# Gates in three parts, expert weights turned in three groups, other banks, and ones multiplied in the drain

**Trace summary.** The page is one execution under the profiler, slowest core; times in us unless marked ns, Lnnn a source line. Parts: engine busy times, 40 slices in busy tenths (PEclk is TensorE's granted clock), DMA queues, the critical chain, the costliest instruction groups (busy, mean ns, idle before and its releaser), DMA issues. The chain is left out here.

```text
span 932.7 us, 11436 instructions
## 1 busy us (share of the span) xinstructions
PE 837.7 (90%) x3910; PEld 527.6 (57%) x3910; DVE 585.4 (63%) x1017; ACT 331.4 (36%) x548; POOL 228.6 (25%) x290
## 2 busy tenths in 40 slices
PE   7889999999469999998999989987679899999986
PEld 5634444443258888887886346546545655565432
DVE  4667777773478999965555424475555666766552
ACT  2456666665132222233432232211232333433310
POOL 3444445530221222211220001013012222231221
PEclk9989999999779999999999999999799999999997
DMA  8784444400222222224223900002240011110000
GB/s 230 225 253 145 161 162 162 164 14 1 97 90 90 90 90 90 90 68 159 90 90 136 366 1 1 1 0 52 62 137 21 16 44 46 46 26 21 12 11 24
DMA packets 34166, 83.63 MB, mean 90 GB/s; under 512 B 7170, under 2 KB 13188, under 8 KB 31012
## 3 DMA queue, kind: packets, MB, share of 16 engines
q1 hardware_dynamic: 31216, 79.34, 25.9%
q10 hardware_dynamic: 2900, 3.66, 1.2%
HBM read 65.54 MB, written 2.10 MB: 73 GB/s over the span
## 5 line engine op out<-in xcount | busy, mean ns | idle before, releaser
L506 DVE TENSOR_REDUCE mx<-ps 128x4 f32<-128x512 f32 x128 | 84.3, 686 | 39.6 <-PE ps L355 38.9
L845 POOL TENSOR_TENSOR RW<-RW,RB 128x1024 f32<-128x1024 f32 (+1 forms) x28 | 53.8, 1922 | 187.4 <-DMA RB<-in_base 187.4
L455 ACT ACTIVATE PT<-ps 128x512 f32<-128x512 f32 x128 | 73.1, 597 | 48.7 <-PE ps L376 48.2
L1899 POOL TENSOR_TENSOR be_var<-be_mv,eps 128x1 f32<-128x1 f32 x40 | 7.7, 192 | 286.0 <-DVE be_mv L1795 269.4
L856 ACT ACTIVATE WH<-RB 128x1024 fp32r<-128x1024 f32 (+1 forms) x28 | 23.7, 846 | 144.1 <-DVE RB L862 105.4
L875 PE MATMUL ps<-XH,WH 128*128 128x512 f32 x224 | 69.6, 392 | 5.7 <-DVE WLO L865 5.7
L1654 ACT ACTIVATE PT<-ps 128x512 f32<-128x512 f32 x64 | 38.2, 597 | 99.8 <-PE ps L1488 99.1
L875 PE MATMUL ps<-XH,WLO 128*128 128x512 f32 x224 | 69.4, 391 | 0.0
L875 PE MATMUL ps<-XLO,WH 128*128 128x512 f32 x224 | 69.4, 391 | 0.0
L376 PE MATMUL ps<-Q,KB 128*128 128x512 f32 x128 | 65.1, 529 | 4.4 <-ACT Q L459 2.3
L355 PE MATMUL ps<-KB,Q 96*128 96x512 f32 x128 | 56.8, 458 | 11.9 <-DVE mx L506 8.8
(11 more groups left out here) (305 smaller groups left out, 1762.9 us busy)
## 6 DMA issues: line engine op xcount, KB each, us to landing
SW<-in_w SPq DMA_DIRECT2D x7, 1536.0 KB, 6.5
SB<-in_base SPq DMA_DIRECT2D x7, 1536.0 KB, 10.0
Q<-QH SPq DMA_DIRECT2D x120, 64.0 KB, 2.0
RW<-in_w SPq DMA_DIRECT2D x14, 512.0 KB, 3.6
RB<-in_base SPq DMA_DIRECT2D x14, 512.0 KB, 4.5
Q<-QL SPq DMA_DIRECT2D x60, 64.0 KB, 2.0
RW<-in_w SPq DMA_DIRECT2D x14, 256.0 KB, 2.8
RB<-in_base SPq DMA_DIRECT2D x14, 256.0 KB, 3.3
```

Source lines behind the costliest of these rows:

```text
L455: nc.scalar.activation(s.PT[:, j % DEPTH, :], ps[:, 2 + j % 2, :], ACT.Exp, scale=SCALE).then_inc(exp_done, 1)
L506: nc.vector.tensor_reduce(s.mx[:, q, g, 0:HL], ps[:, j % 2, :].rearrange("p (h k) -> p h k", h=HL), AX.X, ALU.max).then_inc(s_taken, 1)
L845: nc.gpsimd.tensor_tensor(part(s.RW, first, p), part(s.RW, first, p), part(s.RB, first, p), ALU.subtract).then_inc(diff_done, 1)
```

**Starting point.**

| what | value |
|---|---|
| PE busy | 837.7 us, 90% of the span |
| VectorE busy | 585.4 us, 63% |
| ScalarE busy | 331.4 us, 36% |
| 540 to 560 us: PE busy, granted clock | 18.23 of 20 us, 1.00 |
| 610 to 620 us | 7.57 of 10 us, 0.92 |
| 630 to 640 us | 7.75 of 10 us, 1.00 |
| 650 to 660 us | 4.21 of 10 us, 0.79 |
| 660 to 670 us | 8.04 of 10 us, 0.52 |
| 670 to 680 us | 7.16 of 10 us, 1.00 |
| 910 to 920 us | 5.51 of 10 us, 0.93 |
| 920 to 933 us | 7.87 of 13 us, 0.63 |

**Computes.**

```
x = x + L1_xattn(layernorm(x), ctx)     # softmax(Q K^T) times ctx, Q and K from 512x512 weights
x = x + L1_ffn(layernorm(x))            # main = x W^T; 8 experts, the top 2 of each token by gates:
                                        #   h = relu(layernorm(x gw1^T + gb1)); gates = h gw2^T + gb2
                                        #   w = softmax of the top 2, zero where an expert is over capacity
                                        #   out = main + ((x A) * w) B / 16
x = x + L2_xattn(layernorm(x), ctx, ctx)# 32 query heads in 8 groups of keys and values
x = x + L2_ffn(...)                     # dense, and a router over 4 active experts
x = x + L3_xattn(...); x = x + L3_ffn(...)
```

**Change tried.** The gates are computed in parts of 3, 3 and 2 blocks instead of 4 and 4, and their steps are spread over the turns 5 to 8 of the text loop. The expert weights are multiplied, turned and copied in groups of 2, 3 and 3 blocks instead of one by one. The text weights are turned ahead of the next layer's input. Keys, vectors, counts, expert products and bias scores sit in other banks. The queries of block 1, four expert products and the second vectors are put ahead of the turning of the score maxima. The small loads are issued first and their arithmetic goes ahead of the bias vectors. Two copies into KB go from VectorE to GpSimd. In the last three turns of the second loop TensorE also multiplies ones by ones into a bank that nobody reads.

```diff
-HALF_BATCH = NB // 2
+GATE_PARTS, LORA_PARTS = ((0, 3), (3, 6), (6, 8)), ((0, 2), (2, 5), (5, 8))
...
+    def pe_keep(pe, n):
+
+        for _ in range(n):
+            nc.tensor.matmul(ps[:, T_BANK, 0:P], s.ones[:, :], s.ones[:, :], start=True, stop=True)
...
     def pe_bias_scores(pe, h):
         pe.wait_ge(v_spread, 1)
-        pe.wait_ge(rp_taken, h)
         for c in range(DC):
-            last = nc.tensor.matmul(ps[32 * c:32 * c + 32, T_BANK, :], s.vrep[:, c, :], s.ctxT[:, c, 4 * h:4 * h + 4, :].rearrange("p b k -> p (b k)"), start=True, stop=True)
+            last = nc.tensor.matmul(ps[32 * c:32 * c + 32, (T_BANK, PV)[h], :], s.vrep[:, c, :], s.ctxT[:, c, 4 * h:4 * h + 4, :].rearrange("p b k -> p (b k)"), start=True, stop=True)
         last.then_inc(rp_ready, 1)
...
     def pe_counts(pe):
-        pe.wait_ge(g_gap, 2)
-        pe.wait_ge(rp_taken, 2)
-        for h in range(2):
-            last = nc.tensor.matmul(ps[:, T_BANK, 0:16], s.ones[:, :], s.gcount[:, h, :, :].rearrange("p k e -> p (k e)"), start=(h == 0), stop=(h == 1))
+        pe.wait_ge(g_gap, len(GATE_PARTS))
+        pe.wait_ge(xt_taken, TURN["A", 0])
+        for h in range(len(GATE_PARTS)):
+            last = nc.tensor.matmul(ps[:, XT, 0:16], s.ones[:, :], s.gcount[:, h, :, :].rearrange("p k e -> p (k e)"), start=(h == 0), stop=(h == len(GATE_PARTS) - 1))
         last.then_inc(g_all, 1)
 
-    def pe_lora_turn(pe, b):
-        pe.wait_ge(w_made, b + 1)
+    def pe_lora_turn(pe, n):
+        pe.wait_ge(w_made, n + 1)
+        pe.wait_ge(w_taken, n)
+        if n == 0:
+            pe.wait_ge(t_taken, NB)
+        for i, b in enumerate(range(*LORA_PARTS[n])):
+            last = nc.tensor.transpose(ps[:, SMALL, i * P:(i + 1) * P], s.tw[:, b, :], s.ident)
+        last.then_inc(w_turned, 1)
+
+    LORA_BANK = (DEN, PV, Y, DEN, Y, DEN, Y, DEN)
+
+    def pe_lora(pe, b):
+        for n, (lo, hi) in enumerate(LORA_PARTS):
+            if b == lo:
+                pe.wait_ge(w_taken, n + 1)
         if b == 0:
-            pe.wait_ge(kl_done, 1)
-        else:
-            pe.wait_ge(w_taken, b)
-        if b >= 4:
-            pe.wait_ge(max_rows, 1)
-        nc.tensor.transpose(ps[:, SMALL, 0:P], s.tw[:, b % 2, :], s.ident).then_inc(w_turned, 1)
-
-    def pe_lora(pe, b):
-        pe.wait_ge(w_taken, b + 1)
-        if b == 0:
-            pe.wait_ge(kl_done, 2)
+            pe.wait_ge(t_added, NB)
         elif b == 1:
-            pe.wait_ge(v_done, 2)
+            pe.wait_ge(ag_taken, NB)
+        elif b == 2:
+            pe.wait_ge(main_added, NB)
+        elif b == 3:
+            pe.wait_ge(w_added, 1)
         else:
             pe.wait_ge(w_added, b - 1)
-        nc.tensor.matmul(ps[:, (DEN, Y)[b % 2], :], s.twT[:, b % 2, :], s.lB1, start=True, stop=True).then_inc(w_ready, 1)
+        nc.tensor.matmul(ps[:, LORA_BANK[b], :], s.twT[:, b, :], s.lB1, start=True, stop=True).then_inc(w_ready, 1)
 
...
+        if (kind, b) == ("A", 0):
+            pe.wait_ge(w_made, 1)
...
     def pe_keys(pe, h):
+        pe.wait_ge(g_taken, 2 * DC)
+        for c in range(DC):
+            last = nc.tensor.matmul(ps[:, S_BANK + h, :], s.wk2[:, c, :], s.ctxT[:, c, 4 * h:4 * h + 4, :].rearrange("p b k -> p (b k)"), start=(c == 0), stop=(c == DC - 1))
+        last.then_inc(k_ready, 1)
+
+    def pe_vectors(pe, h, pair):
         if h == 0:
-            pe.wait_ge(t_taken, NB)
-        else:
-            pe.wait_ge(t_added, NB)
-        for c in range(DC):
-            last = nc.tensor.matmul(ps[:, SMALL - h, :], s.wk2[:, c, :], s.ctxT[:, c, 4 * h:4 * h + 4, :].rearrange("p b k -> p (b k)"), start=(c == 0), stop=(c == DC - 1))
-        last.then_inc(k_ready, 1)
-
-    def pe_vectors(pe, h):
-        pe.wait_ge(main_added, NB)
+            pe.wait_ge(rp_taken, 2)
         pe.wait_ge(v_done, h)
-        for b in range(4):
+        for b in (2 * pair, 2 * pair + 1):
             for c in range(DC):
-                last = nc.tensor.matmul(ps[:, Y, b * P:(b + 1) * P], s.ctxT[:, c, 4 * h + b, :], s.wv2[:, c, :], start=(c == 0), stop=(c == DC - 1))
-        last.then_inc(v_ready, 1)
+                last = nc.tensor.matmul(ps[:, T_BANK, b * P:(b + 1) * P], s.ctxT[:, c, 4 * h + b, :], s.wv2[:, c, :], start=(c == 0), stop=(c == DC - 1))
+        if pair:
+            last.then_inc(v_ready, 1)
 
     def pe_queries(pe, b):
         pe.wait_ge(xt_taken, TURN["A", b] + 1)
         if b == 0:
-            pe.wait_ge(ag_taken, NB)
+            pe.wait_ge(w_added, 2)
         elif b >= 3:
...
+    def act_prior(act):
+        act.wait_ge(step, 1)
+        nc.scalar.activation(s.ladj[:, 1, :], s.ladj[:, 0, :], ACT.Ln).then_inc(log_done, 1)
+
     def act_fold(act):
         for y in range(DC):
+            if y == DC - 1:
+                act_prior(act)
...
+    def act_gap(act):
+        act.wait_ge(g_gap, len(GATE_PARTS))
+        nc.scalar.activation(s.gsm[:, 9, :], s.gsm[:, 8, :], ACT.Exp).then_inc(g_exp, 1)
+
+    def act_lora(act, n):
+        lo, hi = LORA_PARTS[n]
+        act.wait_ge(w_turned, n + 1)
+        nc.scalar.activation(s.twT[:, lo:hi, :].rearrange("p b k -> p (b k)"), ps[:, SMALL, 0:(hi - lo) * P], ACT.Copy).then_inc(w_taken, 1)
...
     def act_vectors(act, h):
         act.wait_ge(v_ready, h + 1)
-        nc.scalar.activation(s.VS[:, 4 * h:4 * h + 4, :], ps[:, Y, :].rearrange("p (b k) -> p b k", b=4), ACT.Copy).then_inc(v_done, 1)
+        nc.scalar.activation(s.VS[:, 4 * h:4 * h + 4, :], ps[:, T_BANK, :].rearrange("p (b k) -> p b k", b=4), ACT.Copy).then_inc(v_done, 1)
...
-        half = slice(HALF * h, HALF * h + HALF)
+        half = slice(*GATE_PARTS[h])
+        n = half.stop - half.start
...
-        dve.wait_ge(ag_taken, HALF * (h + 1))
-        link(v.tensor_tensor(hid, s.AGS[:, half, 128:160], gb1, ALU.add))
+        dve.wait_ge(ag_taken, half.stop)
...
+    def dve_gates_softmax(dve, link):
+        sm = lambda k: s.gsm[:, k, :]
         v = nc.vector
-        dve.wait_ge(g_exp, h + 1)
+        dve.wait_ge(g_exp, 1)
...
-            link(v.tensor_tensor(g(1 + k), g(1 + k), over(11 + k, E1), ALU.mult))
+            link(v.tensor_tensor(s.gg[:, 1 + k, :, :], s.gg[:, 1 + k, :, :], sm(11 + k).unsqueeze(2).broadcast_to([P, NB, E1]), ALU.mult))
...
-        link(v.tensor_scalar(s.gallow[:, :], ps[:, T_BANK, 0:16], float(CAPACITY), 1.0 / R1, ALU.is_le, ALU.mult))
+        link(v.tensor_scalar(s.gallow[:, :], ps[:, XT, 0:16], float(CAPACITY), 1.0 / R1, ALU.is_le, ALU.mult))
...
+    def dve_weigh(dve, n):
+        lo, hi = LORA_PARTS[n]
+        nc.vector.tensor_tensor(s.tw[:, lo:hi, :].rearrange("p b (e r) -> p b e r", e=E1), s.AGS[:, lo:hi, 0:128].rearrange("p b (e r) -> p b e r", e=E1),
+                                s.gw[:, lo:hi, :].unsqueeze(3).broadcast_to([P, hi - lo, E1, R1]), ALU.mult).then_inc(w_made, 1)
...
+            for to, of in small_loads:
+                sp.dma_start(to, of).then_inc(small_in, 16)
             for to, of in wt_loads:
...
-            sp.wait_ge(mt_ready, DC)
-            for to, of in small_loads:
-                sp.dma_start(to, of).then_inc(small_in, 16)
             pack_keys(sp, 0)
-            pack_queries(sp, 0, (2, 3))
             pack_keys(sp, 1)
+            pack_queries(sp, 0, (1, 3))
             pack_queries(sp, 1, range(4))
...
-                if b == NB - 2:
+                if b == 4:
                     pool_gates_rstd(pool, 0)
-            pool_gates_rstd(pool, 1)
+                elif b == 6:
+                    pool_gates_rstd(pool, 1)
+            pool_gates_rstd(pool, 2)
             pool.wait_ge(t_taken, NB)
             link["pool"](nc.gpsimd.memset(VE[:, :, :, :, :], 0.0))
+            for p in range(2):
+                nc.gpsimd.tensor_copy(KB[96:128, p, :, :], s.neg2[96:128, :, :]).then_inc(neg_done, 1)
+                pool.wait_ge(neg_done, p + 1)
             pool_rstd(pool, "A", 0)
-            pool_keys(pool, 0)
             pool_rstd(pool, "A", 1)
             pool_vectors(pool, 0)
+            pool_keys(pool, 0)
             pool_keys(pool, 1)
             pool_vectors(pool, 1)
             pool_rstd(pool, "A", 2)
...
-            for n in range(DC):
-                pe_folded_keys(pe, n)
+            pe_folded_keys(pe, 0)
+            pe_folded_keys(pe, 1)
             pe_turn(pe, "L", 0)
-            for h in range(2):
-                pe_bias_scores(pe, h)
+            pe_bias_scores(pe, 0)
+            pe_folded_keys(pe, 2)
+            pe_bias_scores(pe, 1)
+            pe_folded_keys(pe, 3)
...
+                if there(b):
+                    pe_text_turn(pe, b)
                 if there(b - 1):
                     pe_turn(pe, "M", b - 1)
                 if there(b):
-                    pe_text_turn(pe, b)
                     pe_text_out(pe, b)
             pe_keys(pe, 0)
+            pe_counts(pe)
             pe_keys(pe, 1)
-            pe_counts(pe)
-            pe_vectors(pe, 0)
             pe_lora_turn(pe, 0)
+            pe_vectors(pe, 0, 0)
```

(207 more changed lines are left out.)

25 lines of the change are left out of this document (6 added, 19 removed).

**Forecast.** TensorE was taken to bound the kernel where the change acts, so all gain is waiting and slow clock removed: 5 + 2 + 8 + 3 + 3 = 21 us, giving 919 us, with a range of 909 to 930 us.

**After the run.** New time over old: 0.9828, so faster.

The changed kernel takes 923.39 us, the median of four runs (922.2 to 924.79), against 940.19 us before (937.09 to 941.13). The ratio is 0.9828, with a 95% interval of 0.98 to 0.9855, which is 13.6 to 18.8 us less. The forecast was 919 us with a range of 909 to 930.

The account below looks back on a forecast made before the run.

Parts of the forecast that it names:

- Text loop: Text loop: turning the text weights ahead of the next transposes hides the 5.4 us wait for their copy; 5 us gained.
- Start of the function: Bias scores: another bank and the keys between them remove the second score's 2.3 us wait; 2 us gained.
- Queries ahead of the maxima: Passage: block 1's queries and two expert blocks, moved ahead, fill TensorE's wait for packed queries; 8 of 9.4 us gained.
- Gates in three parts: Passage: gates in three parts and grouped turning shorten the chain to the expert weights; 3 us of idle time gained.
- The slow clock: Passage, in the slower outcome: the new wait at the counts drops the clock, some 6 us of half clock more.
- the way to a slower kernel: Text loop and passage: VectorE gate steps delay TensorE, the counts' wait drops the clock; 946 us, chance of slower 0.03.
- Drain: Drain: products of ones run while TensorE would wait and hold the clock at full; 3 us gained.

**Why the prediction was right in its range and wrong about the passage.**

The time fell from 940.19 to 923.39 us where 919 us was forecast. The main cause of the gain, as far as the runs show it, is two waits of TensorE that were removed: that for the copy of the text weights, put behind other work in the text loop (5.3 us from the first text score to the last text output), and the idle time in the drain, filled with products of ones (3.5 us from the last dense product but one to the end). With the text weights alone turned late again, the wait of 5.4 us was back, and the loop took 70.69 us instead of 65.30; without the ones the last dense product took 6.69 us instead of 3.70. By the times these two kernels took 925.36 and 926.75 us, 2.0 and 3.4 us more than the change, each with an interval that overlaps the change's. With both undone, and the queries of the second block put back behind the score maxima, it took 932.27 us, 8.9 us more and clear of the noise: about half of the gain is shown to come from there. Of the other half 1.8 us are at the start of the function; the rest was not taken apart, and its cause stays open.

The gap to the forecast lies in the passage between the loops, which gained 0.2 us instead of 11. That the time still lies well inside the range of 909 to 930 us is in part luck: the 10 us of the steps that held would by themselves have given 930 us. A gain of 1.9 us that was not forecast helped, and the medians differ by 16.8 us where the two traced executions differ by 14.2 us behind the untouched start.

**Text loop, forecast 5 us for the wait for the copied text weights: right for the loop.** TensorE sets its pace: with the wait gone, a turn went from 8.5 to 7.7 us, and the gate steps put into the turns on VectorE cost nothing that shows there. How much of the 5.3 us reaches the end is less sure: put back, the wait cost 3.9 us of the traced execution and 2.0 us of the median.

**Start of the function, forecast 2 us for the wait of the second bias score: right.** The first text score comes 1.8 us earlier after the function's first work (34.11 against 35.94 us), and 1.3 to 1.9 us earlier in the variants. Whether the other bank or the early small loads did it was not taken apart.

**Queries ahead of the maxima, forecast 8 us: the step that failed.** The step said that the 9.4 us between the turning of the maxima and the first turned score would shrink to the copy of the maxima, because the queries of the second block and two expert products fill a wait elsewhere. The gap did shrink, to 2.3 us, and from the first queries to the first turned score 5.0 us did go; but ahead of the first queries the passage took 4.8 us more. With these queries alone put back, the kernel took 923.51 us and the first turned score came 0.65 us earlier: in the old place they hide the copy of the maxima, which otherwise costs TensorE 2.3 us of waiting, and the scores start 1.8 us sooner without them in front. Their 5.86 us before the change was half clock: after the vectors they take 3.84 us in the same place. And the stretch got half of the vectors in return, which took 4.5 us there. The copy of the maxima, put at 1.5 us, takes 1.88.

**Gates in three parts, forecast 3 us: the other step that failed.** The step said that smaller parts shorten the chain to the expert weights. From the copy of the last gate products to the counts it was 632.99 - 620.55 = 12.4 us before and 626.85 - 612.79 = 14.1 us after. The lines of the timeline, before and after:

```profile
620.55 0.30 ACT L1610 ACTIVATE hidden_weights<-ps 128x160 f32<-128x160 f32 x1 [2.46 <-PE ps L1380]
...
632.99 0.62 PE L1395 MATMUL ps<-hidden_weights,ones 128*128 128x16 f32 x4 [1.51 <-DVE gates_weights L1760]
```

```profile
612.79 0.30 ACT L1629 ACTIVATE hidden_weights<-ps 128x160 f32<-128x160 f32 x1 [1.44 <-PE ps L1386]
...
616.50 0.22 DVE L1747 TENSOR_TENSOR gates_weights<-hidden_weights 128x64 f32<-128x64 f32 x1
...
626.85 1.46 PE L1401 MATMUL ps<-hidden_weights,ones 128*128 128x16 f32 x6 [5.95 <-DVE gates_weights L1779]
628.15 6.65 PE L1443 MATMUL ps<-ctxT,hidden_weights 128*128 128x512 f32 x8
```

Two things ate the smaller part. VectorE still had the second part's steps to do, so that the last part began at 616.50 us, 3.4 us behind the end of that copy (613.09). And the two copies that went from VectorE to GpSimd ran just then and held two gate steps for 1.10 and 1.04 us that otherwise take 0.23 and 0.20; with the copies moved some 30 us later the chain was 623.81 - 611.47 = 12.3 us. TensorE, with the counts put ahead of the second keys, stood still for 5.95 us, and the second keys then took 6.65 us, where the first took 3.60.

The Trainium skill, in "SBUF — State Buffer", section "Who interferes with whom", says that a VectorE instruction with two inputs in SBUF contends with a GpSimd instruction that reads SBUF, and that the later of the two waits until the other is done. This trace agrees: the step of two inputs began at 619.48 us, 0.01 us behind the first copy, and lasted 1.10 us, about half of the 2.14 us of both copies. The step behind it, which has one input, was held as well, 1.04 us beside the second copy.

**The slow clock, not in the forecast's likeliest case.** It was named as part of the way to a slower kernel, and part of it came: between the first keys and the first queries the granted clock went from 1.00 to 0.79, while behind the first queries it rose from 0.77 to 0.93. Over the passage it is 0.86 before and in the change, and 0.83 to 0.86 in the six variants. Filling the wait at the counts with the second keys left the first turned score where it was (161.95 against 161.93 us): another wait of 3.09 us appeared, and the vectors ran at the half clock instead. So of the two rearrangements of TensorE's work that were tried here, the queries and the counts, neither brought the first turned score more than 0.65 us forward: what they saved came back in other waits and in the place where the clock fell.

**Drain, forecast 3 us for products of ones in the idle time: right.** The last dense product fell from 6.75 to 3.70 us and its transposes from 1.12 to 0.66, and the granted clock from the last dense product but one to the end rose from 0.78 to 1.00. The Trainium skill, in "TensorE: Matmul & The Clock Gate", section "What's actually happening", says that the throttled clock is the default and that activity releases it; the trace agrees, with the same product at half speed behind 3.34 us of idle and at full speed behind the ones.

Two stretches gained without being in the forecast: 1.9 us between the last text output and the first keys, where the last gate and main products ran at a granted clock of 1.00 instead of 0.89, and 1.4 us in the second loop. The second is no more than executions differ: without the ones, with the same program up to the drain, that loop took 234.92 us, against 234.72 before and 233.32 in the change. Together 1.83 + 5.31 + 1.90 + 0.24 + 1.40 + 3.52 = 14.2 us in the profiled executions, where the forecast summed to 21.

**What to carry to other kernels.**

Take the gain of a moved block of work from the whole stretch between two fixed points, not from the gap that it leaves: a block that stands behind a wait may be hiding that wait, and its long time may be clock that it gets back in the same place. Before a chain is cut into smaller parts, look at whether its engine is free when the last part arrives, and at what the neighbouring engine runs in just that time. Filling an idle stretch of TensorE with products that nobody reads paid here, where a large product follows it at the end of the chain (a drain of 20.4 us with them, 24.8 without).

**What the runs showed of the hardware that was not expected.**

A copy of 32x1024 on GpSimd held a 128x64 step on VectorE to its own end, nearly five times the step's length (1.10 against 0.23 us), so an operation moved off a busy engine can slow that engine more than it did there: the two copies took 1.29 us on VectorE before the change, and 0.87 + 0.84 = 1.71 us of delay from GpSimd. The clock falls at other places from one execution to the next: the same first merge product took 3.70 us in the change, 5.21 us in the kernel without the ones, whose program is the same up to the drain, and 5.40 us in the variant with the copies late. The first two of these executions reached the first turned score 1.4 us apart (161.93 us in the change, 163.30 us without the ones).
